# Attention scores of a head pair as three half-height products in place of two full-height ones, with the copy of k between partitions left out

## The chip, the cores and the metric

The kernel runs on one core of a Trainium2 chip. The metric is the device time of one execution in microseconds (us), taken as the median of the executions timed. Five engines work side by side, each in the order of its own program, and wait for each other through semaphores: TensorE (PE, matrix products; PEld is its loading of the stationary operand), VectorE (DVE), ScalarE (ACT), GpSimd (POOL), and SyncE (SP), which issues most of the DMAs. TensorE writes its results to PSUM, eight banks of 128 partitions by 512 fp32 values; DVE and ACT read them from there.

## The reference

Eight sequences of 256 tokens of width 256 pass one cross-attention layer with 16 heads of width 64 and then one feed-forward layer in which a router picks one of four experts for each token. Only the scores matter here, the fourth line:

```python
q = (xn @ w_q).reshape(B, SQ, NUM_HEADS, DIM_HEAD)
kv = context @ w_kv
k, v = jnp.split(kv, 2, axis=-1)
scores = jnp.einsum('bqhd,bkhd->bhqk', q * SCALE, k)
attn = jax.nn.softmax(scores, axis=-1)
out = jnp.einsum('bhqk,bkhd->bqhd', attn, v).reshape(B, SQ, INNER)
```

SCALE is 64 to the power -0.5, that is 1/8.

## The kernel before

**Numbers in two parts.** To keep fp32 accuracy with one-pass products, an operand x is written as two fp32r values, a high part hi (x rounded) and a low part lo (x minus hi). A product of two such operands is made as hi·hi + hi·lo + lo·hi; the helper `three` (lines 1161 to 1168) does it with three products that add up in one PSUM bank. ACT writes the high parts and DVE, which subtracts, the low parts.

**One pair of heads.** The 64 pairs of heads (8 batches of 8) are numbered u; hp is the number of the pair within its batch b. The projections of a pair (`project_qk`, line 1170) leave q in columns 0 to 255 and k in columns 256 to 511 of one PSUM bank; head 0 of the pair has partitions 0 to 63, head 1 has 64 to 127. ACT (`qk_high`, line 637) and DVE (`qk_low`, line 849) move them to SBUF in a stacked form. For head j the tile q_st (`qst`, line 287) holds the high part of q on the head's own half of the partitions and the low part on the other half. The tile k_mv (`kmv`, line 290) holds, on the head's own half, the high part of k (part 0) and its low part (part 1); two DMAs for each pair (`dup` in SP's program, line 366) copy both to the other half. A product over all 128 partitions with k's high part then gives hi·hi + lo·hi, and one with k's low part hi·lo + lo·lo, so that `scores` makes a head's 256 by 256 scores with four products of 256 columns, two for each half t of the queries:

```python
q = qst(slot, j)[:, t * P:(t + 1) * P]
mm(s_ps[j][:, t * S:(t + 1) * S], q, kmv(slot, j, 0), start=True, stop=False)
last = mm(s_ps[j][:, t * S:(t + 1) * S], q, kmv(slot, j, 1), start=False, stop=True)
```

These are lines 1198 to 1200: eight products for a pair, and each head has a PSUM bank of its own (s_ps). `qk_high` issues four ACT instructions of 64 partitions by 256, and `qk_low` four such DVE instructions.

**After the scores.** DVE takes the row maxima (`maxima`, line 860), ACT the exponentials and their sums (`exponentials`, line 646), DVE the inverse sums (line 867), POOL the normalised weights (`normalise`, line 502). PE transposes these (`transpose_p`, line 1203), ACT copies them out of PSUM (line 657), and `attend` (line 1214) multiplies by v. `attend` works in fp32 and with stationary operands of 64 columns: head 0 writes partitions 0 to 63 and head 1 partitions 64 to 127 of one bank, and the products of the two heads are issued in turn.

**Order of the work.** It is written out by hand in one `body` of each engine, called for every batch; batches 1 to 6 are three passes of a loop of two. In PE's body (line 1276) step hp does `transpose_p` of pair u-1, then `scores` of pair u+1, then, by hp, one of the batch's other jobs (the projection of v for hp 3 to 6, half of the output projection for hp 1 and 2, the rank of the router's choice for hp 7), then `attend` of pair u-1 and `project_qk` of pair u+4. In 19 of the 64 pairs `attend` follows `scores` at once. Transposes of the next x, of the next context and of the feed-forward input, and the v, router and rank jobs use one shared PSUM bank (m_ps) in turn: each waits until DVE or ACT has emptied it (semaphore m_free). DVE's body (line 965) does, in step hp: `out_low` of pair u-2, both `maxima` of pair u+1, `qk_low` of pair u+3, the inverse sums of head 0, the copy of v or of the ranks out of m_ps, the inverse sums of head 1, and parts of the layer norms (`norm_b`, `norm_c`, whose result xn PE transposes at hp 3) and of the router. ACT's body (line 686) does `out_high`, both copies of transposed weights, `qk_high` of pair u+3, the exponentials of pair u+1. SP's body (line 378) waits for `qk_low` and issues the two DMAs of `dup` for pair u+3; at hp 1 it also loads the context of batch b+2. PE waits for these DMAs (semaphores dup_done, lines 1266 and 1303) ahead of `scores`, and each head's `scores` waits for the exponentials of the same head of the pair ahead.

Of the kernel before, what the change touches and what calls it, by code (L numbers as in the profile page):

```python
# [4 lines left out]
F32 = mybir.dt.float32  # L5
# [12 lines left out]
P = 128  # L18
# [3 lines left out]
HP = H // 2  # L22
# [16 lines left out]
def attention_and_routed_ffn(nc, x, ctx, gamma, beta, w_q, w_kv, w_out, b_out, gate,  # L39
# [3 lines left out]
    with es:  # L43
# [26 lines left out]
        def a_sb(name, shape, dt=F32):  # L70
            return phase_a.enter_context(nc.sbuf_tensor(name, shape, dt))
# [9 lines left out]
        q_st = a_sb("q_st", [P, QS * 2 * S], F32R)  # L81
        k_mv = a_sb("k_mv", [P, QS * 2 * 2 * S], F32R)
# [106 lines left out]
        dup_done = [sem(f"dup_done{n}") for n in range(QS)]  # L189
# [97 lines left out]
        def qst(slot, j):  # L287
            return q_st[:, (2 * slot + j) * S:(2 * slot + j + 1) * S]

        def kmv(slot, j, part):  # L290
            c = ((2 * slot + j) * 2 + part) * S
            return k_mv[:, c:c + S]
# [38 lines left out]
        def _(sp):  # L331
# [34 lines left out]
            def dup(u, slot):  # L366

                sp.wait_ge(qk_lo, u + 1)
                for j in range(2):
                    c = (2 * slot + j) * 2 * S  # L370
                    sp.dma_start(k_mv[half(1 - j), c:c + 2 * S].bitcast(F32),
                                 k_mv[half(j), c:c + 2 * S].bitcast(F32)).then_inc(dup_done[slot], 16)

            dup(0, 0)
            dup(1, 1)
            dup(2, 2)

            def body(b, p, b_half):
                u0 = 8 * b
                for hp in range(HP):  # L380
                    if not is_last(b) or hp + 3 < HP:
                        dup(u0 + hp + 3, (hp + 3) % QS)
                    if hp == 1 and not (isinstance(b, int) and b >= B - 2):

                        sp.wait_ge(m_done, job(b, "pc") + 1)
                        nb = b + 2
                        src = ctx[nb] if isinstance(b, int) else ctx[bass.ds(nb, 1)].rearrange("o r d -> (o r) d")
                        sp.dma_start(c_in[:, :].rearrange("p (t d) -> p t d", d=D),
                                     src.rearrange("(t p) d -> p t d", p=P)).then_inc(c_sem, 16)
# [230 lines left out]
        def _(act):  # L620
            a = nc.scalar

            def split_hi(c, arrived):
                if arrived is not None:
                    act.wait_ge(arrived, 16)
                a.activation(chunk(w_hi, wo_hi, c), w1_raw[:, c * CH:(c + 1) * CH], ACT.Copy).then_inc(whi_done, 1)
# [10 lines left out]
            def qk_high(u, slot):  # L637

                act.wait_ge(qk_done, u + 1)
                for j in range(2):  # L640
                    a.activation(qst(slot, j)[half(j), :], qk_ps[slot % 2][half(j), 0:S], ACT.Copy, scale=SCALE)  # L641
                for j in range(2):
                    last = a.activation(kmv(slot, j, 0)[half(j), :], qk_ps[slot % 2][half(j), S:2 * S], ACT.Copy)  # L643
                last.then_inc(qk_hi, 1)
# [119 lines left out]
        def _(dve):  # L764
# [34 lines left out]
            def split_lo(c):  # L799
                dve.wait_ge(whi_done, SPLIT.index(c) + 1)  # L800
                v.tensor_tensor(chunk(w_lo, wo_lo, c), w1_raw[:, c * CH:(c + 1) * CH],
                                chunk(w_hi, wo_hi, c).bitcast(F32), ALU.subtract).then_inc(wlo_done, 1)
# [46 lines left out]
            def qk_low(u, slot):  # L849
                dve.wait_ge(qk_hi, u + 1)  # L850
                for j in range(2):

                    v.scalar_tensor_tensor(out=qst(slot, j)[half(1 - j), :], in0=qk_ps[slot % 2][half(j), 0:S], scalar=SCALE,  # L853
                                           in1=qst(slot, j)[half(j), :].bitcast(F32), op0=ALU.mult, op1=ALU.subtract)
                for j in range(2):
                    last = v.tensor_tensor(kmv(slot, j, 1)[half(j), :], qk_ps[slot % 2][half(j), S:2 * S],  # L856
                                           kmv(slot, j, 0)[half(j), :].bitcast(F32), ALU.subtract)
                last.then_inc(qk_lo, 1)
# [299 lines left out]
        def _(pe):  # L1158
# [36 lines left out]
            def scores(u, slot, j):  # L1195
                wait(pe, exp_done, 2 * (u - 1) + j + 1)
                for t in range(TB):
                    q = qst(slot, j)[:, t * P:(t + 1) * P]
                    mm(s_ps[j][:, t * S:(t + 1) * S], q, kmv(slot, j, 0), start=True, stop=False)  # L1199
                    last = mm(s_ps[j][:, t * S:(t + 1) * S], q, kmv(slot, j, 1), start=False, stop=True)  # L1200
                last.then_inc(s_done, 1)
# [64 lines left out]
            pe.wait_ge(dup_done[0], 32)  # L1266
            scores(0, 0, 0)
            scores(0, 0, 1)
# [7 lines left out]
            def body(b, p, b_half):  # L1276
# [7 lines left out]
                for hp in range(HP):  # L1284
# [15 lines left out]
                    if not (last and hp == HP - 1):  # L1300
                        slot = (hp + 1) % QS

                        pe.wait_ge(dup_done[slot], 32 * (b * (HP // QS) + (hp + 1) // QS + 1))
                        scores(u + 1, slot, 0)
                        scores(u + 1, slot, 1)
# [143 lines left out]
```

## Time and profile before

| what | us |
|---|---|
| three timed executions | 632.27, 634.36, 634.92 |
| their median | 634.36 |
| span of the profiled execution, first to last instruction | 631.2 |
| what the median has beyond this span | 3.2 |

| engine | busy, us | share of the span |
|---|---|---|
| PE | 549.6 | 87% |
| DVE | 471.1 | 75% |
| ACT | 362.2 | 57% |
| POOL | 251.2 | 40% |

The profiled execution has a span of 631.2 us; its own time with what lies around the span is not given on the page, so the 3.2 us between span and median stand for that. The attention of the eight batches fills the span from about 26 to 455 us; a stretch in which the last batch's tokens are routed follows, to 493 us, and then the experts, to the end. Busy time of PE is counted to the modelled end of each product. Since products overlap, one of 256 columns may be shown with 0.28 us although the next one starts 0.12 us after it: it is the distance between starts that tells what a product costs, and an idle time of PE is counted only from the modelled end.

### The profile page before, as it was taken

What the parts mean: (1) busy time and instruction counts of PE and PEld (TensorE: products, weight loads), DVE (VectorE), ACT (ScalarE), POOL (GpSimd) and SP (SyncE); (2) the same over time, 40 slices, a digit from 0 to 9 for tenths busy, and PEclk for the clock granted to TensorE, in tenths of its full rate; (3) what the DMA queues carried; (4) which work ended last, traced back from release to release, by engine and by line L of the source; (5) the groups of instructions that cost most, each with busy time, mean ns of one, the idle gap of its engine ahead of it and who ended that gap; (6) DMA issues with size and microseconds to landing.
All of it is one profiled execution on the core that took longest, in us unless ns stands there. A gap on an engine that the chain in (4) does not pass through costs nothing.

```text
span 631.2 us, 13339 instructions
## 1 busy us (share of the span) xinstructions
PE 549.6 (87%) x3946; PEld 472.0 (75%) x3947; DVE 471.1 (75%) x1125; ACT 362.2 (57%) x1083; POOL 251.2 (40%) x302
## 2 busy tenths in 40 slices
PE   1779999999979999998999999898850799999995
PEld 1668887878868777886887787787640598988995
DVE  5598789799777979987797998877559855555543
ACT  3876887686675668667577867776780112112111
POOL 2465343443443334434333543443667123223222
PEclk9999999999998999999799999999875699999999
DMA  8622641121212112121211211225940111111100
GB/s 287 194 61 89 205 126 34 45 59 51 52 44 59 33 34 67 50 50 36 65 36 34 67 33 34 50 54 173 312 141 17 34 35 34 42 36 39 36 26 15
DMA packets 29988, 45.62 MB, mean 72 GB/s; under 512 B 4335, under 2 KB 18032, under 8 KB 29808
## 3 DMA queue, kind: packets, MB, share of 16 engines
q1 hardware_dynamic: 22912, 30.87, 18.3%
q10 hardware_dynamic: 5344, 9.96, 4.7%
q0 software_dynamic: 1680, 4.22, 1.9%
q8 instruction: 16, 0.26, 0.2%
q14 instruction: 36, 0.29, 0.1%
HBM read 22.06 MB, written 6.60 MB: 45 GB/s over the span
## 4 chain that ended last, share of the span: by engine, by line
PE 55%; DVE 23%; issue 9%; ACT 9%; DMA 2%; POOL 1%; DVEq 0%; SPq 0%; POOLq 0%; ACTq 0%
PE bank L1165 12%; PE bank L1167 11%; PE bank L1166 11%; PE bank L1222 6%; PE bank L1210 5%; DVE xn L792 3%; DVE neg_max L863 3%; ACT p_sb L651 3%; DVE q_st L853 3%; PE bank L1383 3%; DVE k_mv L856 2%; PE bank L1199 2%; PE bank L1200 2%; PE bank L1191 2%; ACT q_st L641 2%
## 5 line engine op out<-in xcount | busy, mean ns | idle before, releaser
L507 POOL TENSOR_TENSOR p_sb<-p_sb,inv_sum 128x512 f32<-128x512 f32 x128 | 132.2, 1054 | 202.4 <-DVE inv_sum L870 202.3
L659 ACT ACTIVATE pt_sb<-bank 128x512 f32<-128x512 f32 x128 | 69.8, 598 | 95.9 <-PE bank L1210 95.9
L651 ACT ACTIVATE p_sb<-bank,neg_max 128x256 f32<-128x256 f32 x256 | 117.7, 472 | 12.3 <-DVE neg_max L863 11.1
L863 DVE TENSOR_REDUCE neg_max<-bank 128x2 f32<-128x512 f32 x128 | 82.1, 683 | 24.7 <-PE bank L1200 24.4
L1222 PE MATMUL bank<-pt_sb,v_sb 128*64 128x256 f32 x512 | 72.9, 407 | 16.0 <-DVE o_lo L876 15.0
L755 ACT ACTIVATE h1t_hi<-bank 128x512 fp32r<-128x512 f32 x38 | 20.8, 596 | 102.6 <-PE bank L1383 102.6
L1199 PE MATMUL bank<-k_mv,q_st 128*128 128x256 f32 x256 | 69.0, 303 | 2.6 <-DMA k_mv<-k_mv 2.6
L1210 PE MATMUL bank<-ident,p_sb 128*128 128x128 f32 x512 | 68.2, 277 | 0.0
L853 DVE SCALAR_TENSOR_TENSOR q_st<-bank,q_st 64x256 fp32r<-64x256 f32 x128 | 54.1, 422 | 14.7 <-ACT k_mv L643 12.8
L1200 PE MATMUL bank<-k_mv,q_st 128*128 128x256 f32 x256 | 63.6, 281 | 0.0
L1222 PEld LDWEIGHTS bank<-pt_sb,v_sb 128*64 128x64 f32 x512 | 33.0, 141 | 40.6 <-issue 29.5
L1210 PEld LDWEIGHTS bank<-ident,p_sb 128*128 128x128 f32 x512 | 59.3, 144 | 1.1 <-issue 1.1
L856 DVE TENSOR_TENSOR k_mv<-bank,k_mv 64x256 fp32r<-64x256 f32 x128 | 54.0, 422 | 1.7
L611 POOL DMA_INDIRECT out_x<-y_sb,idx x19 | 19.0, 1001 | 85.5 <-DVE y_sb L1124 85.5
L651 ACT ACTIVATION_READ_ACCUMULATOR p_sb<-bank,neg_max 128x1 f32 x256 | 51.9, 203 | 0.0
L1199 PEld LDWEIGHTS bank<-k_mv,q_st 128*128 128x128 f32 x256 | 48.5, 190 | 2.8 <-DMA k_mv<-k_mv 2.8
L641 ACT ACTIVATE q_st<-bank 64x256 fp32r<-64x256 f32 x128 | 48.1, 376 | 3.3 <-PE bank L1167 2.0
L643 ACT ACTIVATE k_mv<-bank 64x256 fp32r<-64x256 f32 x128 | 48.5, 379 | 1.5
L1200 PEld LDWEIGHTS bank<-k_mv,q_st 128*128 128x128 f32 x256 | 48.7, 190 | 0.0
L1165 PE MATMUL bank<-xt_hi,w_hi 128*128 128x256 f32 x128 | 43.4, 339 | 2.6 <-DVE ct_lo L832 1.5
L1165 PEld LDWEIGHTS bank<-xt_hi,w_hi 128*128 128x128 f32 x128 | 25.3, 198 | 24.4 <-issue 21.8
L1165 PE MATMUL bank<-w_hi,h1t_hi 128*128 x152 | 42.3, 279 | 1.1 <-DVE h1t_lo L1108 1.1
(147 smaller groups left out, 1502.7 us busy)
## 6 DMA issues: line engine op xcount, KB each, us to landing
k_mv<-k_mv SPq DMA_DIRECT2D x128, 128.0 KB, 2.3
w_lo<-in_we ACTq DMA_DIRECT2D x4, 1024.0 KB, 5.3
w_lo<-in_we ACTq DMA_DIRECT2D x1, 4096.0 KB, 14.2
xg<-expert_rows SPq DMA_DIRECT2D x19, 129.5 KB, 2.1
c_in<-in_ctx SPq DMA_DIRECT2D x8, 256.0 KB, 2.8
expert_rows<-xn SPq DMA_DIRECT2D x5, 388.5 KB, 4.4
x_all<-in_x SPq DMA_DIRECT2D x1, 1792.0 KB, 11.6
x_all<-in_be ACTq DMA_DIRECT2D x1, 1536.0 KB, 7.5
```

Of the source, the lines that this page charges most:

```text
L507: g.tensor_tensor(pv, pv, rs, ALU.mult).then_inc(norm_done, 1)
L651: last = a.activation(p_sb[:, (slot * TB + t) * S:(slot * TB + t + 1) * S], s_ps[j][:, t * S:(t + 1) * S], ACT.Exp, bias=neg_max[:, slot * ...
L659: a.activation(pt_sb[:, j * TB * S:(j + 1) * TB * S], t_ps[j][:, :], ACT.Copy).then_inc(pt_done, 1)
L853: v.scalar_tensor_tensor(out=qst(slot, j)[half(1 - j), :], in0=qk_ps[slot % 2][half(j), 0:S], scalar=SCALE, in1=qst(slot, j)[half(j), :].b ...
L863: v.tensor_reduce(neg_max[:, slot * TB:(slot + 1) * TB], s_ps[j][:, :].rearrange("p (t k) -> p t k", t=TB), AX.X, ALU.max, negate=True).th ...
L1165: mm(outp, lh, rh, start=first and k == 0, stop=False)
L1166: mm(outp, lh, rl, start=False, stop=False)
L1167: last = mm(outp, ll, rh, start=False, stop=final and k == n - 1)
L1199: mm(s_ps[j][:, t * S:(t + 1) * S], q, kmv(slot, j, 0), start=True, stop=False)
L1200: last = mm(s_ps[j][:, t * S:(t + 1) * S], q, kmv(slot, j, 1), start=False, stop=True)
L1210: last = nc.tensor.transpose(t_ps[j][:, kt * S + t * P:kt * S + (t + 1) * P], p_sb[:, c:c + P], ident[:, :])
L1222: last = mm(o_ps[half(j), 0:S], v_sb[:, c:c + DH], pt_sb[:, (j * TB + kt) * S:(j * TB + kt + 1) * S], start=(kt == 0), stop=(kt == TB - 1))
```

## The change

The tiles q_st and k_mv give way to qk_hi_sb and qk_lo_sb, which hold q and k of a pair side by side in the layout of the PSUM bank: head 0 on partitions 0 to 63, head 1 on 64 to 127. ACT writes the high parts of a pair with one instruction of 128 by 512, and DVE the low parts with one. The factor SCALE moves into the high and low parts of w_q, which are made once at the start. SP's `dup`, its 128 DMAs and the semaphores dup_done are gone; PE waits for `qk_low` itself. `scores` makes hi·hi, hi·lo and lo·hi with products over 64 partitions, head 0 on the lower half of the partitions and head 1 on the upper half, in turn: twelve products for a pair. They wait for the exponentials of both heads of the pair ahead.

```diff
+        qk_hi_sb = a_sb("qk_hi_sb", [P, QS * 2 * S], F32R)
+        qk_lo_sb = a_sb("qk_lo_sb", [P, QS * 2 * S], F32R)
...
+        def q_of(w, slot, j, t):
+            c = 2 * slot * S + t * P
+            return w[half(j), c:c + P]
+
+        def k_of(w, slot, j):
+            c = (2 * slot + 1) * S
+            return w[half(j), c:c + S]
...
-                for hp in range(HP):
-                    if not is_last(b) or hp + 3 < HP:
-                        dup(u0 + hp + 3, (hp + 3) % QS)
-                    if hp == 1 and not (isinstance(b, int) and b >= B - 2):
+                if not (isinstance(b, int) and b >= B - 2):
...
-                a.activation(chunk(w_hi, wo_hi, c), w1_raw[:, c * CH:(c + 1) * CH], ACT.Copy).then_inc(whi_done, 1)
+                a.activation(chunk(w_hi, wo_hi, c), w1_raw[:, c * CH:(c + 1) * CH], ACT.Copy,
+                             scale=SCALE if c < CK else 1.0).then_inc(whi_done, 1)
...
-                for j in range(2):
-                    a.activation(qst(slot, j)[half(j), :], qk_ps[slot % 2][half(j), 0:S], ACT.Copy, scale=SCALE)
-                for j in range(2):
-                    last = a.activation(kmv(slot, j, 0)[half(j), :], qk_ps[slot % 2][half(j), S:2 * S], ACT.Copy)
-                last.then_inc(qk_hi, 1)
+                a.activation(qk_pair(qk_hi_sb, slot), qk_ps[slot % 2][:, :], ACT.Copy).then_inc(qk_hi, 1)
...
+                if c < CK:
+                    v.scalar_tensor_tensor(out=chunk(w_lo, wo_lo, c), in0=w1_raw[:, c * CH:(c + 1) * CH], scalar=SCALE,
+                                           in1=chunk(w_hi, wo_hi, c).bitcast(F32), op0=ALU.mult,
+                                           op1=ALU.subtract).then_inc(wlo_done, 1)
...
+                v.tensor_tensor(qk_pair(qk_lo_sb, slot), qk_ps[slot % 2][:, :],
+                                qk_pair(qk_hi_sb, slot).bitcast(F32), ALU.subtract).then_inc(qk_lo, 1)
...
+            def scores(u, slot):
+
+                pe.wait_ge(qk_lo, u + 1)
+                wait(pe, exp_done, 2 * u)
+                parts = ((qk_hi_sb, qk_hi_sb), (qk_hi_sb, qk_lo_sb), (qk_lo_sb, qk_hi_sb))
                 for t in range(TB):
+                    for n, (qw, kw) in enumerate(parts):
+                        for j in range(2):
+                            last = mm(s_ps[j][:, t * S:(t + 1) * S], q_of(qw, slot, j, t), k_of(kw, slot, j),
+                                      start=(n == 0), stop=(n == 2))
+                            if t == TB - 1 and n == 2:
+                                last.then_inc(s_done, 1)
...
-            pe.wait_ge(dup_done[0], 32)
-            scores(0, 0, 0)
-            scores(0, 0, 1)
+            scores(0, 0)
```

`qk_pair(w, slot)` is the 512 columns of a slot, q and then k.

## Rows read from the trace of the kernel before

**Rows 1.** The page's head: span and instructions of the core.

```profile
span 631.2 us, 13339 instructions
```

**Rows 2.** One pass of the loop: busy us of PE, PEld, DVE, ACT, POOL; PE clock.

```profile
127.20:238.50 111.30, 103.36 (x770) 87.62 (x769) 93.06 (x237) 77.40 (x245) 44.99 (x50) 0.97 0.20 48
```

**Rows 3.** Waits of PE: total us, times, longest.

```profile
PE bank L1222 <- DVE o_lo L876: 15.0, 7, 3.8
PE bank L1191 <- DVE xn L792: 14.3, 8, 10.3
PE bank L1191 <- DVE v_sb L838: 5.5, 7, 1.7
...
PE bank L1199 <- DMA k_mv<-k_mv: 2.6, 1, 2.6
PE bank L1191 <- DVE rkc L920: 1.9, 5, 0.4
```

**Rows 4.** Groups by line: count, busy us, mean ns, idle before.

```profile
L1222 PE MATMUL bank<-pt_sb,v_sb 128*64 128x256 f32 x512 | 72.9, 407 | 16.0 <-DVE o_lo L876 15.0
...
L853 DVE SCALAR_TENSOR_TENSOR q_st<-bank,q_st 64x256 fp32r<-64x256 f32 x128 | 54.1, 422 | 14.7 <-ACT k_mv L643 12.8
...
L856 DVE TENSOR_TENSOR k_mv<-bank,k_mv 64x256 fp32r<-64x256 f32 x128 | 54.0, 422 | 1.7
...
L641 ACT ACTIVATE q_st<-bank 64x256 fp32r<-64x256 f32 x128 | 48.1, 376 | 3.3 <-PE bank L1167 2.0
L643 ACT ACTIVATE k_mv<-bank 64x256 fp32r<-64x256 f32 x128 | 48.5, 379 | 1.5
...
L832 DVE TENSOR_TENSOR ct_lo<-bank,ct_hi 128x512 fp32r<-128x512 f32 x8 | 5.5, 692 | 0.7 <-ACT ct_hi L630 0.5
...
L630 ACT ACTIVATE ct_hi<-bank 128x512 fp32r<-128x512 f32 x8 | 4.8, 603 | 2.8 <-PE bank L1191 2.8
```

**Rows 5.** Timeline, from the transposed weights through the scores of one pair.

```profile
223.87 1.04 PE L1210 MATMUL bank<-ident,p_sb 128*128 128x128 f32 x8
...
224.66 0.36 PE L1199 MATMUL bank<-k_mv,q_st 128*128 128x256 f32 x1
224.74 0.19 PEld L1200 LDWEIGHTS bank<-k_mv,q_st 128*128 128x128 f32 x1
...
225.69 0.39 PE L1165 MATMUL bank<-w_hi,ct_hi 128*128 128x512 f32 x1
```

**Rows 6.** The same timeline, PE just ahead of `attend` and just behind it.

```profile
226.62 0.39 PE L1166 MATMUL bank<-w_lo,ct_hi 128*128 128x512 f32 x1
...
226.85 0.39 PE L1167 MATMUL bank<-w_hi,ct_lo 128*128 128x512 f32 x1
...
228.40 0.28 PE L1166 MATMUL bank<-xt_lo,w_hi 128*128 128x256 f32 x1
```

**Rows 7.** Narrow windows within this `attend`: its first four products, its last two.

```profile
227.17 0.65 PE L1222 MATMUL bank<-pt_sb,v_sb 128*64 128x256 f32 x4
...
227.87 0.39 PE L1222 MATMUL bank<-pt_sb,v_sb 128*64 128x256 f32 x2
228.18 0.39 PE L1165 MATMUL bank<-xt_hi,w_hi 128*128 128x256 f32 x1
```

**Rows 8.** The same timeline, DVE from the maxima to the copy of v.

```profile
225.41 1.29 DVE L863 TENSOR_REDUCE neg_max<-bank 128x2 f32<-128x512 f32 x2 [0.33 <-PE bank L1200]
...
227.05 0.86 DVE L853 SCALAR_TENSOR_TENSOR q_st<-bank,q_st 64x256 fp32r<-64x256 f32 x2 [0.35 <-ACT k_mv L643]
...
228.81 0.17 DVE L870 RECIPROCAL inv_sum<-row_sum 128x2 f32<-128x2 f32 x1
...
229.01 0.69 DVE L838 COPY v_sb<-bank 128x512 f32<-128x512 f32 x1
```

**Rows 9.** Timeline, last exponential of a pair and the next pair's scores.

```profile
247.96 0.21 ACT L651 ACTIVATION_READ_ACCUMULATOR p_sb<-bank,neg_max 128x1 f32 x1
...
248.76 0.36 PE L1199 MATMUL bank<-k_mv,q_st 128*128 128x256 f32 x1
```

More of the change, by code:

```diff
@@ L80, in attention_and_routed_ffn @@
         wo_lo = a_sb("wo_lo", [P, (WCH - CO) * CH], F32R)
-        q_st = a_sb("q_st", [P, QS * 2 * S], F32R)
-        k_mv = a_sb("k_mv", [P, QS * 2 * 2 * S], F32R)
+        qk_hi_sb = a_sb("qk_hi_sb", [P, QS * 2 * S], F32R)
+        qk_lo_sb = a_sb("qk_lo_sb", [P, QS * 2 * S], F32R)
         v_sb = a_sb("v_sb", [P, 2 * TB * CH])
@@ L188, in attention_and_routed_ffn @@
         qk_done, qk_hi, qk_lo = sem("qk_done"), sem("qk_hi"), sem("qk_lo")
-        dup_done = [sem(f"dup_done{n}") for n in range(QS)]
         s_done, mx_done, exp_done, norm_done = sem("s_done"), sem("mx_done"), sem("exp_done"), sem("norm_done")
@@ L285, in stage_col, with qk_pair @@
             return stage[:, p * TB * RW:(p + 1) * TB * RW].rearrange("p (t k) -> p t k", t=TB)[:, :, k:k + 1]
[L287 to L292, printed above, removed]
+        def q_of(w, slot, j, t):
[4 more added lines that the diff above has]
+            return w[half(j), c:c + S]
+        def qk_pair(w, slot):
+            return w[:, 2 * slot * S:2 * (slot + 1) * S]
         def o_cols(p, hp):
@@ L364, in _ @@
                          ctx[1].rearrange("(t p) d -> p t d", p=P)).then_inc(c_sem, 16)
-            def dup(u, slot):
-                sp.wait_ge(qk_lo, u + 1)
-                for j in range(2):
[L370 to L376, printed above, removed]
-            def body(b, p, b_half):
-                u0 = 8 * b
-                for hp in range(HP):
-                    if not is_last(b) or hp + 3 < HP:
-                        dup(u0 + hp + 3, (hp + 3) % QS)
-                    if hp == 1 and not (isinstance(b, int) and b >= B - 2):
[L385 to L389, printed above, removed]
+            def body(b, p, b_half):
+                if not (isinstance(b, int) and b >= B - 2):
+                    sp.wait_ge(m_done, job(b, "pc") + 1)
+                    nb = b + 2
+                    src = ctx[nb] if isinstance(b, int) else ctx[bass.ds(nb, 1)].rearrange("o r d -> (o r) d")
+                    sp.dma_start(c_in[:, :].rearrange("p (t d) -> p t d", d=D),
+                                 src.rearrange("(t p) d -> p t d", p=P)).then_inc(c_sem, 16)
             body(0, 0, 0)
@@ L639, in qk_high @@
                 act.wait_ge(qk_done, u + 1)
-                for j in range(2):
-                    a.activation(qst(slot, j)[half(j), :], qk_ps[slot % 2][half(j), 0:S], ACT.Copy, scale=SCALE)
-                for j in range(2):
-                    last = a.activation(kmv(slot, j, 0)[half(j), :], qk_ps[slot % 2][half(j), S:2 * S], ACT.Copy)
-                last.then_inc(qk_hi, 1)
+                a.activation(qk_pair(qk_hi_sb, slot), qk_ps[slot % 2][:, :], ACT.Copy).then_inc(qk_hi, 1)
             def exponentials(u, par, j):
@@ L800, in split_lo @@
                 dve.wait_ge(whi_done, SPLIT.index(c) + 1)
-                v.tensor_tensor(chunk(w_lo, wo_lo, c), w1_raw[:, c * CH:(c + 1) * CH],
-                                chunk(w_hi, wo_hi, c).bitcast(F32), ALU.subtract).then_inc(wlo_done, 1)
+                if c < CK:
+                    v.scalar_tensor_tensor(out=chunk(w_lo, wo_lo, c), in0=w1_raw[:, c * CH:(c + 1) * CH], scalar=SCALE,
+                                           in1=chunk(w_hi, wo_hi, c).bitcast(F32), op0=ALU.mult,
+                                           op1=ALU.subtract).then_inc(wlo_done, 1)
+                else:
+                    v.tensor_tensor(chunk(w_lo, wo_lo, c), w1_raw[:, c * CH:(c + 1) * CH],
+                                    chunk(w_hi, wo_hi, c).bitcast(F32), ALU.subtract).then_inc(wlo_done, 1)
             def norm_a(b):
@@ L850, in qk_low @@
                 dve.wait_ge(qk_hi, u + 1)
[L851 to L858, printed above, removed]
+                v.tensor_tensor(qk_pair(qk_lo_sb, slot), qk_ps[slot % 2][:, :],
+                                qk_pair(qk_hi_sb, slot).bitcast(F32), ALU.subtract).then_inc(qk_lo, 1)
             def maxima(u, par, j):
@@ L1193, in transposes @@
                 last.then_inc(m_done, 1)
-            def scores(u, slot, j):
-                wait(pe, exp_done, 2 * (u - 1) + j + 1)
+            def scores(u, slot):
+                pe.wait_ge(qk_lo, u + 1)
+                wait(pe, exp_done, 2 * u)
+                parts = ((qk_hi_sb, qk_hi_sb), (qk_hi_sb, qk_lo_sb), (qk_lo_sb, qk_hi_sb))
                 for t in range(TB):
[L1198 to L1201, printed above, removed]
+                    for n, (qw, kw) in enumerate(parts):
[4 more added lines that the diff above has]
+                                last.then_inc(s_done, 1)
             def transpose_p(u, par, j):
@@ L1300, in body @@
                     if not (last and hp == HP - 1):
[L1301 to L1305, printed above, removed]
+                        scores(u + 1, (hp + 1) % QS)
                     if hp == 0 and first:
```

## Prediction, made before the change was run

> **What bounds the kernel now.** I read the views from coarse to fine. The page gives the span, 631.2 us [rows 1]; the median of the timed runs, 634.36, is 3.2 above it, so I sum on the span and add 3.2. The stretches show that in one pass of the loop (two batches, 111.30 us) PE is busy for 103.36 us at a granted clock of 0.97, DVE for 93.06 and ACT for 77.40 [rows 2]: PE is close to full, and DVE is the next. The waits of PE then say what its few holes are [rows 3]: in the batches they end on DVE, on the low part of the output (o_lo), the normalised x (xn), the copy of v and the copy of the ranks (rkc), and once, at the start, on the DMA that copies k. So two questions decide: does the new form of the scores cost PE more or less time, and how much earlier does DVE reach the work that PE waits for? "Slower" or "faster" below 0.5% (3.2 us) is what a measurement of this kernel can hardly tell from no change.
>
> **PE, the scores.** Before, the eighth transposed tile starts at about 224.64 (eight records from 223.87, 0.11 apart), the eight products of the scores follow, and the next job starts at 225.69 [rows 5]: 1.05 us after the last transpose's start, that is 8 x 0.12 and the transpose's own 0.11. After, there are twelve products of the same 256 columns. What they cost depends on whether the two heads, on different halves of the rows, run side by side. No row shows two halves of the rows. The nearest is `attend`, which puts its two heads on two halves of the columns: its last two products together take 0.39 us [rows 7], and a single one has a mean of 0.407 [rows 4], so two of them run at the same time. Four of them end at 0.65, so the second pair began 0.26 after the first; from there to the last pair, 227.43 to 227.87, is two steps of 0.22. I take side by side for the scores too: six steps of 0.12, 0.72 us in place of 0.96. The bounds are 0.72 and, one after the other, 12 x 0.12 = 1.44.
>
> A change of the array's form costs something besides. At `attend` the product ahead of it starts at 226.85 and would be done in 0.23 (its neighbour's step, 226.62 to 226.85) [rows 6], but `attend` starts at 227.17: 0.09 lost. On the way out the last pair starts at 227.87, needs 0.22, and the next job starts at 228.18 [rows 7]: 0.09 lost; and its second product comes 0.22 after the first [rows 6] where 0.12 is usual: 0.10 lost, a weight load that nothing covers. I charge the scores the same, 0.09 + 0.10 on the way in (a load of 128 columns) and 0.19 on the way out. From the last transpose's start that makes 0.11 + 0.19 + 0.72 = 1.02, which is 0.03 less than before, and 0.19 more where another full-height job follows. `attend`, which follows directly in 19 of the 64 pairs, pays for its own entry today. Sum: 45 x 0.16 - 19 x 0.03 = 6.6, so **+6 us** on PE. Bounds: with no price for the change of form, 64 x (0.72 - 0.96) = -15; one after the other, +6 + 64 x 0.72 = +52.
>
> The Trainium skill (TensorEngine Tiling, "Key Properties") says that a change of the tiling mode drains TensorE. The trace agrees at `attend` with its 0.09 in and 0.09 out; no row shows it for halves of the rows, where by that rule my +6 holds rather than -15.
>
> **ACT and DVE.** For a pair ACT has four instructions of 376 and 379 ns, 1.51 us, and gets one of 128x512, for which the copy of the context stands: 603 ns [rows 4]. That is 0.91 us less, 58 us over 64 pairs. DVE has four of 422 ns, 1.69 us, and gets one of 692 [rows 4]: 1.00 less, 64 us. Neither engine is the bound, so only what PE waits for counts. In a pair of the loop DVE starts the maxima at 225.41, `qk_low` at 227.05 after a wait of 0.35 for ACT, the inverse sum at 228.81 and the copy of v at 229.01 [rows 8]. After, both heads' scores end together, so the maxima start some 0.4 later (the scores' last product against the fourth of eight), at 225.8, and end at 227.1; ACT is done long before, `qk_low` ends at 227.8, the copy of v starts at about 228.05: 0.95 earlier. The exponentials, which the inverse sum needs, start after the first maximum at 226.5 and no longer behind four ACT instructions, so they don't hold it.
>
> What this gives back [rows 3], adding to each idle time 0.16, since idle counts from a modelled end (0.28 long, 0.12 apart): the copy of v, seven waits of 5.5, of which six of 0.63 go, 6 x 0.79, and 0.95 of the longest, 5.7 us in all; xn without its first wait of 10.3, seven of 0.57, all gone, 5.1 us; the ranks and o_lo stand in one DVE chain at each of seven batch borders and come 0.95 earlier there, 6.6 us. What is late next at the borders is still o_lo: its waits of up to 3.8 shrink, since most of them is not DVE's instructions. Sum **-17.4 us**.
>
> **The start, and what costs nothing.** The first scores wait 2.6 us, with the 0.16, for the DMAs of k; they go. What is late next is `qk_low` of the first pair, which gets 1.9 us faster with ACT's part. **-3 us.** SP loses 128 DMAs; its context load no longer queues behind those of two pairs, and PE never waited for it in these rows. The new wait for both heads' exponentials is ahead of `scores` with all of PE behind it; the exponentials end at 248.17 and the next scores start at 248.76 [rows 9], and they come earlier, so I price it at nothing; without that cover it would be one head's two exponentials at most. The new wait for `qk_low` replaces a later one. The factor in w_q sits in eight instructions at the start that keep their sizes: nothing.
>
> **Sum.** 631.2 + 3.2 + 6 - 17.4 - 3 = 619.8: **620 us**, 2.3% under the median.
>
> **Rivals.** (1) *In turn*: the two halves don't run side by side, and the change does not do what it says. PE pays up to +52, gets the same 20.4 back, and the time is 634.4 + 52 - 20.4 = 666; if only the weight loads go one after the other, at the 0.11 of the transposes' steps [rows 5], 12 x 0.11 = 1.32 in place of 0.72 gives 658. It decides from a step of 0.16 for a pair of products: there PE's loss eats the 20.4. For it: PE is the bound, and no row shows halves of the rows. Against it: `attend` overlaps two halves of the columns almost fully [rows 7]. The Trainium skill (TensorE: Matmul & The Clock Gate, "The mechanism") says that a weight load overlaps products in flight only on other rows, which would leave each new pair's loads uncovered. The trace disagrees for the full-height scores: the load at 224.74 runs under the product of 224.66 to 225.02 on the same rows [rows 5]. Chance 0.24.
>
> (2) *Free change of form*: the array's form changes at no cost. -15 in place of +6: 599. Against it stand the 0.09 and 0.10 of `attend`. Chance 0.14.
>
> (3) *Partly side by side*: a third of the overlap is lost, steps of 0.16, 64 x 6 x 0.04 = +15: 635, no difference. The Trainium skill (TensorE: Matmul & The Clock Gate, "Measured speedup vs the span model") has 3.07 times for four row tiles; by that share my estimate for two tiles would be a step of 0.15. `attend` with its 0.39 for two speaks against it. Chance 0.10.
>
> **How the numbers follow.** My forecast has 0.52, with a range of its own from 612 to 628: the price of a form change halved or raised by half (6 us), the waits given back to 17.4 plus or minus 5. Half of rival 2 lies under 600 and about half of rival 1 over 658; with both left out, the range from 600 to 658 holds some 0.8. Faster: 0.52 + 0.14 and a third of rival 3, 0.69; slower 0.24 and a little of rival 3, 0.25; the same 0.06.
>
> **What would show it.** The products of `scores` start in pairs less than 0.02 us apart, with 0.12 from pair to pair; starts 0.12 apart one by one mean rival 1. Ahead of the first pair and behind the last stand 0.1 to 0.2 us of PE time that nothing covers; without them, rival 2. `qk_high` has 64 instructions near 603 ns and `qk_low` 64 near 692. PE's waits for v_sb, xn and rkc are almost gone and those for o_lo are 1 us shorter at most borders; if they stand, something other than DVE's load made them. The prediction is wrong if PE's time per pass doesn't rise by 1.5 to 2 us, or if another wait takes the place of those removed.

## The result, and the profile after

The median fell from 634.64 us (632.27 to 634.96, four runs) to **604.45 us** (600.38 to 605.10, four runs): a ratio of 0.952, with an interval from 0.949 to 0.956. The forecast had 620, the range 600 to 658. The sign was right, but the gain is 30 us where I had worked out 14: twice as much. The time lies in the wide range and outside the forecast's own, 612 to 628; the wide one reaches down to it because of rival 2, whose mechanism the rows below refute, so that is luck. The profiled execution has a span of 603.4 us, 27.8 less than before [rows 1].

The page after: the head, two engines' busy lines, and the queues that bring in instructions (packets, MB, share).

```profile
span 603.4 us, 13331 instructions
...
PE 546.0 (90%) x4202; PEld 456.8 (76%) x4203; DVE 389.9 (65%) x933; ACT 305.7 (51%) x891; POOL 250.4 (42%) x302
...
q8 instruction: 35, 0.57, 0.4%
q14 instruction: 13, 0.11, 0.1%
```

Before, the same two queues read as follows; they become the main clue below.

```profile
q8 instruction: 16, 0.26, 0.2%
q14 instruction: 36, 0.29, 0.1%
```

The waits of PE after, columns as in [rows 3]:

```profile
PE bank L1174 <- DVE xn L776: 10.3, 1, 10.3
...
PE bank L1210 <- DVE o_lo L859: 3.6, 2, 3.2
PE bank L1174 <- issue: 2.5, 2, 1.5
...
PE bank L1186 <- ACT p_sb L635: 0.3, 1, 0.3
```

Against [rows 3], the waits for v_sb, rkc and the DMA of k are gone, and of those for xn only the first, at the start, is left. All that was forecast. But o_lo went from 15.0 to 3.6, and of that 3.2 is one wait in the first batch: at the batch borders almost nothing is left, where the forecast had left most of it. A line is new: twice PE waited for nothing that the profile shows ("issue").

Stretches after, columns as in [rows 2]: from the first batches to the first border, and a whole pass of the loop from border to border.

```profile
80.00:121.00 41.00, 41.00 (x338) 33.56 (x334) 28.27 (x73) 24.01 (x75) 16.99 (x20) 1.00 0.00 1
...
223.40:325.30 101.90, 100.90 (x834) 82.73 (x832) 71.77 (x188) 63.21 (x197) 44.58 (x50) 1.00 0.04 12
```

A pass took 111.30 us and takes 101.90; PE is without a hole but for 1.00 us, and the granted clock is 1.00. PE is now the bound in the plain sense; DVE fell from 93.06 to 71.77.

Groups after, columns as in [rows 4]: the two new copies, and the scores' products.

```profile
L840 DVE TENSOR_TENSOR qk_lo_sb<-bank,qk_hi_sb 128x512 fp32r<-128x512 f32 x64 | 43.5, 679 | 2.1 <-ACT qk_hi_sb L628 2.1
...
L1186 PE MATMUL bank<-qk_hi_sb 64*128 64x256 f32 x256 | 42.6, 329 | 0.3 <-ACT p_sb L635 0.3
L628 ACT ACTIVATE qk_hi_sb<-bank 128x512 fp32r<-128x512 f32 x64 | 38.7, 605 | 1.9 <-PE bank L1150 1.9
```

679 and 605 ns, against 692 and 603 in the forecast.

The timeline of PE after, one pair (start, us, engine, line), the answer to [rows 5]:

```profile
202.23 1.03 PE L1198 MATMUL bank<-ident,p_sb 128*128 128x128 f32 x8
203.20 0.38 PE L1186 MATMUL bank<-qk_hi_sb 64*128 64x256 f32 x2
203.42 0.28 PE L1186 MATMUL bank<-qk_lo_sb,qk_hi_sb 64*128 64x256 f32 x2
203.54 0.28 PE L1186 MATMUL bank<-qk_hi_sb,qk_lo_sb 64*128 64x256 f32 x2
...
203.89 0.28 PE L1186 MATMUL bank<-qk_hi_sb,qk_lo_sb 64*128 64x256 f32 x2
204.10 0.50 PE L1148 MATMUL bank<-w_hi,ct_hi 128*128 128x512 f32 x1
204.44 0.40 PE L1149 MATMUL bank<-w_lo,ct_hi 128*128 128x512 f32 x1
```

The "x2" are the two heads, which start some 3 ns apart. The eighth transpose starts at about 203.00 and is done in 0.11, so 0.09 is lost ahead of the first pair. From the second pair on the step is 0.12. The first takes 0.22, so 0.10 is lost; the last starts at 203.89, needs 0.12 and is followed at 204.10, so 0.09 is lost; the next job's second product comes 0.34 after its first, where 0.23 is usual, so 0.11 is lost. From the first of the eight transposes to the next job it is 1.87 us, against 1.82 in [rows 5], and with the 0.11 the pair costs 0.16 more. That is the forecast's number for a pair that a full-height job follows. Over 62 of the 64 pairs in the two traces these distances add up to less: 37 pairs followed by a projection cost 0.15 more each, the 6 followed by the ranks 0.04 less, and the 19 followed by `attend`, where it doesn't wait, 0.05 less. That makes some 4.4 us on PE where the forecast had worked out 6.6.

**Where the other time came from.** DVE copies the ranks once per batch (rkc, 130.6 to 473.5 before, 123.0 to 445.4 after, eight times each). The distances of these copies cut the run into batches. In the table, "turn" is an interval in which the loop goes from one pass to the next. The rows between are experiments, told below.

| us | to the first copy | batch | turn | batch | turn | batch | last | behind it |
|---|---|---|---|---|---|---|---|---|
| before | 130.6 | 52.9 | 58.4 | 52.9 | 59.0 | 52.9 | 44.6 | 22.2 |
| before, DVE's loop written out | 131.6 | 52.6 | 52.7 | 52.6 | 52.7 | 52.5 | 44.4 | 22.3 |
| changed, `qk_low` in four | 129.4 | 52.9 | 56.2 | 52.9 | 56.4 | 52.9 | 45.0 | 22.3 |
| changed, DVE's count kept | 123.4 | 50.8 | 53.7 | 50.8 | 53.4 | 50.8 | 44.0 | 22.3 |
| changed | 123.0 | 50.4 | 52.1 | 50.4 | 51.6 | 50.4 | 44.2 | 23.4 |
| changed, PE's loop written out | 123.4 | 50.4 | 50.8 | 50.4 | 50.7 | 50.4 | 43.8 | 20.7 |

From before to changed: 7.6 us up to the first copy, 2.5 in each of five batches (12.5), and what a turn costs beyond a batch fell from 5.5 + 6.1 to 1.7 + 1.2, which is 8.7 more. The end gives back 0.8, which makes 28.0; what follows the eighth copy is 0.3 longer, and the span is 27.8 shorter. The end is not the scores' doing: there PE waits 2.7 us for another of DVE's results in both kernels (the router's `hot`), and behind that wait the granted clock differs, 0.76 over 7 us before (450.5 to 457.5) and 0.51 after (420.9 to 427.9).

What happened at a turn before, in the timeline (DVE, then PE):

```profile
185.87 0.28 PE L1200 MATMUL bank<-k_mv,q_st 128*128 128x256 f32 x1
189.42 0.42 DVE L876 TENSOR_TENSOR o_lo<-bank,o_hi 128x256 fp32r<-128x256 f32 x1 [3.20 <-issue]
189.99 1.97 PE L1222 MATMUL bank<-pt_sb,v_sb 128*64 128x256 f32 x8 [3.84 <-DVE o_lo L876]
```

The stretches of before around it, columns as in [rows 2]:

```profile
186.00:190.00 4.00, 0.16 (x4) 0.04 (x2) 0.76 (x4) 1.88 (x5) 2.03 (x2) 0.76 0.12 45
190.00:192.50 2.50, 2.50 (x11) 1.42 (x12) 2.43 (x6) 2.03 (x9) 0.00 (x0) 0.50 0.13 45
```

DVE stood still for 3.20 us without waiting for anything that the profile shows, PE stood behind it for 3.84, and then the granted clock was 0.50 (1.2 GHz): `attend` took 1.97 us instead of 1.08. At both turns the clock was 0.50 for 6.8 us (188.1 to 194.9 and 300.7 to 307.5). DVE's two stops, and two shorter ones of ACT at the same places, stand in the waits of before as

```profile
DVE o_lo L876 <- issue: 6.3, 2, 3.2
...
ACT o_hi L665 <- issue: 1.7, 2, 0.9
```

After, the place of the first turn reads:

```profile
174.32 0.28 PE L1150 MATMUL bank<-ct_hi,w_lo 128*128 128x256 f32 x1
176.09 0.66 PE L1174 MATMUL bank<-ident,c_in 128*128 128x128 f32 x4 [1.49 <-issue]
176.63 0.42 DVE L859 TENSOR_TENSOR o_lo<-bank,o_hi 128x256 fp32r<-128x256 f32 x1 [0.41 <-issue]
```

DVE's stop is 0.41 now, ACT's is gone, and it is PE that stops, for 1.49. The transfers of instructions give a clue. In a pass of the loop before (191 to 290 us), the queue line reads

```profile
q14 instruction: 5, 0.04, 0.1%
```

and no q8 stands there; in the same stretch after, there is no q14, and

```profile
q8 instruction: 9, 0.15, 0.6%
```

So before, in every pass, instructions were fetched in packets of 8 KB (0.04 MB in 5), and after in packets of 16 KB on another queue (0.15 MB in 9). DVE's body of a pass and ACT's are 48 instructions shorter after (three for each of 16 pairs) and PE's is 64 products longer. My theory from here on: DVE's long body had to be fetched again in every pass, with a stop at the turn, and the short one has not; PE's is the other way round. The Trainium skill (Runtime: NRT & Kernel Launch, "Instruction fetch mechanics") says that a taken branch to code outside the small window of loaded instructions has to wait for a DMA. The two profiles agree, with 3.20 and 0.41 us of DVE.

### The profile page after: what moved, and what is told of

Read it like the earlier page. It is cut to its first block, busy times and chain, and to the rows that moved or that the text cites. A ratio compares the mean times of both kernels' runs of the same rounds, so it can differ in the third digit from the quotient of the medians.

```text
span 603.4 us, 13331 instructions
## 1 busy us (share of the span) xinstructions
PE 546.0 (90%) x4202; PEld 456.8 (76%) x4203; DVE 389.9 (65%) x933; ACT 305.7 (51%) x891; POOL 250.4 (42%) x302
## 2 busy tenths in 40 slices
DMA packets 19744, 28.95 MB, mean 48 GB/s; under 512 B 2287, under 2 KB 15984, under 8 KB 19568
## 4 chain that ended last, share of the span: by engine, by line
PE 86%; DVE 7%; ACT 2%; issue 2%; POOL 1%; DMA 1%; POOLq 0%; SPq 0%; DVEq 0%; ACTq 0%
PE bank L1148 19%; PE bank L1149 16%; PE bank L1150 16%; PE bank L1210 10%; PE bank L1186 9%; PE bank L1198 9%; PE bank L1365 3%; PE bank L1174 2%; DVE g_ex L1049 2%; PE bank L1232 1%; ACT p_sb L635 1%; DMA w_lo<-in_w_q 1%; POOL w_lo L511 1%; PE bank L1345 1%; DVE neg_max L846 1%
## 5 line engine op out<-in xcount | busy, mean ns | idle before, releaser
L1210 PE MATMUL bank<-pt_sb,v_sb 128*64 128x256 f32 x512 | 71.2, 400 | 4.3 <-DVE o_lo L859 3.6
L739 ACT ACTIVATE h1t_hi<-bank 128x512 fp32r<-128x512 f32 x38 | 20.7, 596 | 103.0 <-PE bank L1365 103.0
L840 DVE TENSOR_TENSOR qk_lo_sb<-bank,qk_hi_sb 128x512 fp32r<-128x512 f32 x64 | 43.5, 679 | 2.1 <-ACT qk_hi_sb L628 2.1
L1186 PE MATMUL bank<-qk_hi_sb 64*128 64x256 f32 x256 | 42.6, 329 | 0.3 <-ACT p_sb L635 0.3
L1149 PE MATMUL bank<-w_lo,h1t_hi 128*128 x152 | 42.0, 276 | 0.0
L1150 PE MATMUL bank<-w_hi,h1t_lo 128*128 x152 | 42.0, 276 | 0.0
L628 ACT ACTIVATE qk_hi_sb<-bank 128x512 fp32r<-128x512 f32 x64 | 38.7, 605 | 1.9 <-PE bank L1150 1.9
L1148 PE MATMUL bank<-wo_hi,o_hi 128*128 128x256 f32 x128 | 38.5, 301 | 0.0
L1150 PE MATMUL bank<-ct_hi,w_lo 128*128 128x256 f32 x128 | 36.7, 287 | 0.0
L1149 PE MATMUL bank<-ct_lo,w_hi 128*128 128x256 f32 x128 | 36.7, 287 | 0.0
```

The source lines that it names most:

```text
L628: a.activation(qk_pair(qk_hi_sb, slot), qk_ps[slot % 2][:, :], ACT.Copy).then_inc(qk_hi, 1)
L840: v.tensor_tensor(qk_pair(qk_lo_sb, slot), qk_ps[slot % 2][:, :], qk_pair(qk_hi_sb, slot).bitcast(F32), ALU.subtract).then_inc(qk_lo, 1)
L1148: mm(outp, lh, rh, start=first and k == 0, stop=False)
L1149: mm(outp, lh, rl, start=False, stop=False)
L1150: last = mm(outp, ll, rh, start=False, stop=final and k == n - 1)
L1186: last = mm(s_ps[j][:, t * S:(t + 1) * S], q_of(qw, slot, j, t), k_of(kw, slot, j), start=(n == 0), stop=(n == 2))
```

## The experiments

The changed kernel was timed with the first series alone. The kernel before was timed again beside each group of experiments (medians 633.1 us for 1 to 4, 632.7 for 5 to 8, 632.1 for 9 and 10), and the ratios are to these; a difference of two or three us between experiments of different groups says little without the trace.

**1. DVE's count of instructions alone.** `qk_low` is cut into four instructions, three of them tiny, so DVE's loop is as long as before while its work hardly grows.

```diff
-                v.tensor_tensor(qk_pair(qk_lo_sb, slot), qk_ps[slot % 2][:, :], ...
+                for a, z in ((0, 506), (506, 508), (508, 510), (510, 512)):
+                    last = v.tensor_tensor(qk_pair(qk_lo_sb, slot)[:, a:z], ...
```

> The changed kernel, with DVE's one instruction for the low parts of a pair cut into four of 506, 2, 2 and 2 columns: DVE's program has as many instructions as in the kernel before, but only some 0.3 us more work for a pair. Theory (instruction count): the two turns of the loop cost the kernel before 3.2 us of DVE each because DVE's loop body was too long to stay loaded, and the change shortened it; with the count restored, DVE's instruction queue (q14, 13 packets after, 36 before) fetches again in every pass, DVE idles some 3 us at a turn, PE waits for o_lo there again, and the time rises from 604.5 by 4 to 9 us, to 608 to 613. Rival (DVE's time, or the DMAs of k that are gone): the count does not matter, q14 stays near 13 packets, no wait of PE for o_lo of more than 1 us in the loop, and the time stays within 604 to 606.

Measured: 608.7 us (607.8 to 609.4), ratio 0.964 [0.960, 0.967]. DVE's waits and the queue in this kernel:

```profile
DVE o_lo L861 <- issue: 5.9, 2, 3.1
```

```profile
q14 instruction: 24, 0.20, 0.1%
```

After, they read 0.7 in two and 13 packets. The stop is back, with the fetches, at nearly no work: the number of instructions makes it, not their time. The turns take 2.9 and 2.6 us more than a batch, where the changed kernel has 1.7 and 1.2. That is 2.6 of the 8.7: with its lighter work DVE runs further ahead, PE waits for o_lo at the turns for 1.74 and 1.35 us where before it waited 3.84 and 3.75, and the clock behind it stays at 1.00.

**2. DVE's work too.** `qk_low` in four instructions of 64x256, as before the change.

```diff
+                for n in range(2):
+                    for j in range(2):
+                        s = slice((2 * slot + n) * S, (2 * slot + n + 1) * S)
+                        last = v.tensor_tensor(qk_lo_sb[half(j), s], qk_ps[slot % 2][half(j), n * S:(n + 1) * S], ...
```

> The changed kernel, with the low parts made by four DVE instructions of 64x256 again (1.0 us more for a pair, and the old count). Theory (DVE's work and count were what PE waited for): the waits of PE for xn, v_sb, rkc and o_lo come back, about 20 us by the kernel before's holes and more at the turns of the loop: 616 to 626. Rival (ACT's shorter work or the missing DMAs gave the time back): the waits stay away, 604 to 609.

Measured: 628.6 us (625.0 to 631.4), ratio 0.993 [0.990, 0.997], a little above the expectation. PE's waits of before are back, that for v_sb by half:

```profile
PE bank L1178 <- DVE xn L776: 15.9, 8, 11.3
PE bank L1214 <- DVE o_lo L863: 13.2, 7, 3.1
...
PE bank L1178 <- DVE v_sb L827: 2.5, 7, 1.4
```

A batch takes 52.9 us, as before the change. The turns take 3.3 and 3.5 more, not 5.5 and 6.1: PE waits there for o_lo for 3.08 and 2.92 us, but the clock behind it stays at 1.00. By the ratios, 0.993 here and 0.952 for the change, some 26 of the 30 us hang on DVE's three instructions fewer per pair; all the rest of the change, with DVE left as it was, brings about 4 (2 to 7 by the interval).

**3. The order of the two heads.** Head 0's three products, then head 1's, instead of in turn.

```diff
-                    for n, (qw, kw) in enumerate(parts):
-                        for j in range(2):
+                    for j in range(2):
+                        for n, (qw, kw) in enumerate(parts):
```

> The changed kernel, with the twelve products of a pair in another order: all three of head 0, then all three of head 1, for each half of the queries, so that neighbours are on the same half of the rows and in the same bank. Theory (the heads run side by side only when they alternate): three of each four steps cost a full 0.12 us, ten or so steps in place of six, and as PE is the bound the time rises by 64 x 4 x 0.12 = 31 to 64 x 6 x 0.12 = 46 us, to 635 to 651. Rival (PE reorders products, or the time is not PE's): 604 to 610.

Measured: 602.6 us (602.3 to 605.3), ratio 0.955 [0.951, 0.960]: no different from the change. **My theory fell.** The timeline still has pairs:

```profile
202.39 0.39 PE L1186 MATMUL bank<-qk_hi_sb 64*128 64x256 f32 x2
202.61 0.29 PE L1186 MATMUL bank<-qk_lo_sb,qk_hi_sb 64*128 64x256 f32 x2
202.73 0.29 PE L1186 MATMUL bank<-qk_hi_sb,qk_lo_sb 64*128 64x256 f32 x2
```

The two of a pair start 10 ns apart, though three places apart in the program: head 1's half of the rows does not wait until head 0's earlier products are through. What lets the two heads overlap is which rows they use, not the order in which they are written.

**4. The kernel before, with DVE's loop written out.** Nothing else is changed; DVE has all its instructions, but no turn.

```diff
-            batches(body, dve)
+            for b in range(B):
+                body(b, b % 2, b // 2)
```

> The kernel before, with DVE's loop written out (eight bodies in a row, no branch back), everything else as it was. Theory (the loop's turn costs DVE an instruction fetch): the 3.2 us of DVE at the two turns go, PE's wait for o_lo there falls from 3.8 to about 1 us, and PE's clock does not fall behind it: 2 x (2.8 to 4.4) = 6 to 9 us less than the kernel before, 626 to 629. Rival (the 3.2 us are a wait that the profile does not show, or a fetch that a straight program needs too): 633 to 636.

Measured: 620.6 us (619.8 to 621.4), ratio 0.982 [0.978, 0.987]; the gain is 12 us where I expected 6 to 9. In the table the turns fall from 58.4 and 59.0 to 52.7, nearly the 52.6 of a batch. The stretch behind the first turn's place, columns as in [rows 2]:

```profile
186.70:190.00 3.30, 2.76 (x23) 2.17 (x22) 2.80 (x8) 3.02 (x10) 1.94 (x2) 1.00 0.12 43
190.00:193.00 3.00, 2.78 (x25) 2.30 (x23) 2.96 (x9) 2.98 (x10) 1.60 (x3) 1.00 0.49 130
```

The granted clock is 1.00 where it was 0.50: that is what I had counted too small in the 6 to 9. A loop's turn costs before 3.8 us of waiting and some 2 more of half clock behind it. ACT's stops at the turns are still there (0.89 and 1.05 us), and they cost nothing.

**5. The changed kernel, with PE's loop written out** (the same edit as in 4, for PE).

> The changed kernel, with PE's loop written out (eight bodies in a row, no branch back). Theory (a loop body that no longer stays loaded costs its engine a fetch at each turn): after the change it is PE whose instruction queue (q8, 16 packets before, 35 after) fetches in every pass, and PE idles 1.5 and 1.0 us at the two turns for no other engine; a straight program is fetched ahead, so these go: 2 to 4 us less than the changed kernel's 604.5, 600 to 602.5. Rival (a straight program waits for its fetches too, or the holes are something else): 604 to 607.

Measured: 600.5 us (600.0 to 601.2), ratio 0.950 [0.946, 0.954]; span 598.8 against 603.4. The two "issue" waits of 2.5 us are gone, and the turns are a batch long but for 0.4, although q8 still brings 30 packets (35 in the changed kernel): the stop belongs to the turn and not to the fetching as such. Up to the seventh copy of the ranks 2.1 of the 4.6 us are gained, all of it in the turns; 2.7 are in the table's last column, where the clock behind the wait for `hot` stays at 1.00 this time (419.2 to 426.2), and that is not shown to come from the edit. The intervals of this ratio and the change's overlap. Between kernels without such stops, 4 and 5, the change is worth 20 us (620.6 to 600.5).

**6. ACT's part undone.** `qk_high` in four instructions of 64x256, cut as in 2.

> The changed kernel, with the high parts made by four ACT instructions of 64x256 again (0.9 us more of ACT for a pair). Theory (what PE waited for was DVE; ACT had room): the exponentials end some 0.6 us later, the inverse sums and the copies of v and of the ranks with them; a part of PE's waits for v_sb and rkc comes back, at most 13 waits of 0.5 us and one of 1 at the start: 605 to 612. Rival (ACT's relief was worth as much as DVE's): 618 to 628.

Measured: 608.9 us (608.0 to 609.8), ratio 0.964 [0.959, 0.969]. It costs 4.5 us over the changed kernel, by waits of PE that stay short:

```profile
PE bank L1214 <- DVE o_lo L863: 5.2, 5, 3.2
...
PE bank L1214 <- ACT pt_sb L647: 1.6, 4, 0.7
...
PE bank L1190 <- ACT p_sb L639: 1.3, 5, 0.5
```

ACT's stop at the turns is back as well, and with it packets on q14:

```profile
ACT o_hi L653 <- issue: 2.1, 2, 1.2
```

```profile
q14 instruction: 24, 0.20, 0.1%
```

DVE's stop stays at 0.41 here. So q14 brings the instructions of ACT as well as DVE's, and each of the two makes about half of its fall from 36 packets to 13. The turns take 1.6 and 1.2 us more than a batch, as in the changed kernel: ACT's stop costs nothing there, and what counts in the change is DVE's.

**7. The price of a change of form.** The product of v (`project_v`) moves behind `attend`, so that `attend` follows the scores directly in more pairs.

```diff
-                    if hp in (3, 4):
-                        project_v(job(b, f"v1{'ab'[hp - 3]}"), 1, hp - 3, p)
...
                     if not (first and hp == 0):
                         attend(u - 1, (hp - 1) % HP)
+                    if hp in (3, 4):
+                        project_v(job(b, f"v1{'ab'[hp - 3]}"), 1, hp - 3, p)
```

> The changed kernel, with the projection of v moved behind attend in PE's order, so that attend follows the scores directly in 30 more pairs and the array's form changes twice less per pair. Theory (a way out to a full-height product costs 0.09 and an uncovered load of 0.10): 30 x 0.19 = 6 us less, less what attend then waits for the transposed weights (ACT's copies): 598.5 to 603. Rival (the change of form is free, or attend waits for ACT's copies for as long as the projection had covered): 604 to 612.

Measured: 601.5 us (599.1 to 601.7), ratio 0.950 [0.946, 0.954]; span 600.0, so 3.4 less. Part of the saving goes into new waits for o_lo, as `attend` comes earlier: 5.0 us in 8, against 3.6 in 2. The intervals of this ratio and the change's overlap too; a batch is 49.9 us long in place of 50.4.

**8. What side by side is worth.** Both heads take the same half of the rows: head 1's scores are computed from head 0's q and k.

```diff
-            return w[half(j), c:c + P]
+            return w[half(0), c:c + P]
...
-            return w[half(j), c:c + S]
+            return w[half(0), c:c + S]
```

> The changed kernel, with both heads' products made from the lower half of the partitions: the scores of head 1 are computed from head 0's q and k, everything else is done as before. Theory (two products run side by side only because they lie on different halves of the rows; the order in which they are issued, head by head or in turn, does not matter since each half takes its own next product): nothing is left to run side by side, twelve steps of 0.12 in place of six, 64 x 0.72 = 46 us more on PE, which is the bound: 640 to 652. Rival (the array overlaps any two 64-row products, or the scores' products are not what PE's time is made of): 604 to 612.

Measured: 649.0 us (648.8 to 650.0), ratio 1.027 [1.022, 1.032]. The timeline:

```profile
216.47 0.50 PE L1186 MATMUL bank<-qk_hi_sb 64*128 64x256 f32 x2
216.81 0.39 PE L1186 MATMUL bank<-qk_lo_sb,qk_hi_sb 64*128 64x256 f32 x2
217.04 0.40 PE L1186 MATMUL bank<-qk_hi_sb,qk_lo_sb 64*128 64x256 f32 x2
```

Here "x2" are two products one after the other, 0.23 to 0.24 for both, where the halves need 0.12: on two halves the overlap is whole. It is worth 44.5 us over the changed kernel's time, and without it the change would have been slower than before: rival 1 had its mechanism and its sign right.

**9. The DMAs back.** SP gets its 128 transfers of 128 KB again, on a spare tile that nobody reads (`spare`); PE waits for none.

```diff
+            def dup(u, n, before):
+                sp.wait_ge(qk_lo, u + 1)
...
+                for j in range(2):
+                    sp.dma_start(spare[half(1 - j), (1 + n) * 2 * S:(2 + n) * 2 * S],
+                                 spare[half(j), 0:2 * S]).then_inc(moved[n], 16)
```

> The changed kernel (604.4 us), to which SP's 128 transfers of 128 KB are given back: they copy halves of a spare tile that nobody reads, and SP waits for the same instruction of VectorE as before. My theory: of the change's gain the transfers carry only the start's wait of 2.6 us (which does not come back here, as TensorE waits for none of them), and beside it they cost nothing: 603 to 606 us. The rival: transfers in flight slow the rest, the fetches of instructions and of weights first of all, and part of the 30 us came from their going: 608 us or more, with longer waits in the chain of waits at the loop turns.

Measured: 602.6 us (601.2 to 605.8), ratio 0.954 [0.950, 0.957], with 45.75 MB moved in place of 28.95; that is 0.4 us below the range I expected. The transfers cost nothing beside their wait at the start; the rival falls.

**10. Both improvements**, 5 and 7 in one kernel.

> The changed kernel with TensorE's loop written out (alone: 600.5 us against 604.4) and the product of v moved behind attend, so that attend stands next to the scores (alone: 601.5 us). My theory: one takes away the engine's own stops at the loop turns, the other a change of form in each pair, which are different microseconds, so the gains add up: 604.4 - 3.9 - 3.0 = 597.5, so 596.5 to 599 us. The rival: the second kernel's waits for o_lo (5.0 us) stand where the first's stops were taken out, and the gains overlap: 600 to 601.5 us.

Measured: 599.0 us (598.0 to 600.1), ratio 0.948 [0.945, 0.951]. The span is 596.2, 7.2 under the change, where 4.6 and 3.4 would add up to 8.0; o_lo is waited for ten times now, 5.8 us. Up to the seventh copy of the ranks, before the end's clock comes in, it gains 4.9 us, where 5 and 7 have 2.1 and 3.9 there: the two add up in part. By the times alone, whose intervals overlap with those of 5 and 7, it is not settled. It is the fastest kernel of the study.

## Why the prediction was half right

**What held.** The scores on PE: side by side at 0.12, with 0.09 and 0.10 lost on the way in, 0.09 and 0.11 on the way out, and 0.16 for a pair; the sign of the +6 stands, its size over all pairs is nearer 4. The Trainium skill (TensorEngine Tiling (Array Packing), "Key Properties") says that a change of the tiling mode drains TensorE; the 0.09 ahead of the first pair and the 0.09 behind the last agree. Right besides: ACT's and DVE's new durations; the waits for xn, the copy of v and the ranks, which went; the DMAs at nothing (experiment 9); the new wait for the exponentials, 0.3 us once. Rival 1 was the right thing to fear (experiment 8), and rivals 1 and 3 are out by the 0.12. Rival 2's 599 lies near the measured time by luck: the change of form does cost. (The prediction's sum as written comes to 620.0, not 619.8; its forecast is the same.)

**The step that failed** is the one on the borders: "What is late next at the borders is still o_lo: its waits of up to 3.8 shrink, since most of them is not DVE's instructions." The long ones were not instructions in work, but they were instructions in number. I saw a wait of 3.8 us that 0.95 us of DVE's time could not explain, put the rest down as something that stays, and did not ask what DVE did in it. DVE's own waits in the trace of before show it: 3.20 us of "issue" just at the turn of the loop. So the turns were forecast like any batch and gave 8.7 us more. Experiment 4 shows the cause: without DVE's turn the 11.6 us beyond a batch are gone. Experiment 1 shows that the number of instructions brings the stop back, and with it 2.6 of the 8.7; with DVE's work too (experiment 2) it is 3.9. What is left goes with the half clock, which stood behind the turns of before and of no other kernel here; why it fell there and not behind the 3.08 us of experiment 2 stays open. One of the prediction's own signs of being wrong came as well: PE's stop of 2.5 us at the turns takes the place of a part of the waits removed.

**Two terms were too small besides.** The prediction counted seven borders with waits for o_lo and the ranks; the trace of before has five. The other two waits for o_lo stand in the first batch, where 3.2 us are still there after, and in the last, where 1.7 us fell to 0.4. By the forecast a batch gains 17.4/7 for the waits less 6/8 for PE, 1.7; it gained 2.5. At a plain border the waits for o_lo, about 1 us each, went wholly, as did those for the ranks, while I had given back 0.95 for both; PE's smaller cost adds to it. Five batches make 4.0. Up to the first copy of the ranks the forecast has 3 + 1.7, and 7.6 came: with the DMA of k (2.6) went the wait for the low part of k (1.1 in the waits of before) and three of 0.3 to 0.6 for v and the transposed weights, which I had not counted. These 2.9, the 4.0 and the 8.7, less some 2 at the end of the run that I forecast to gain and that didn't, make the 13.4 by which the span's gain beats the forecast, to 0.2. The end's own 22.2 to 23.4 goes with the clock behind the wait for `hot`: experiments 3 and 9, with the scores on the same halves, have 22.3.

**A test that was badly chosen.** That PE's time per pass rises by 1.5 to 2 us could not be read from the busy row: that fell from 103.36 to 100.90, since the pass before held a stretch at half clock and each wait has a modelled end in its busy time, which is as far as I can account for it. The timeline showed the term; the sum did not.

## What to carry to other kernels

When an engine that others wait for stands on "issue" at the turn of a loop, look at the instruction queues and at the length of its body: a few instructions fewer, or the loop written out, can be worth more than the work they do. Cut the run at an event that comes once per round and compare the intervals before costing a wait; the turns stood out by 6 us in the profile of before. And an engine close to full gains only what its holes hold, so each hole needs a cause of its own, found on the engine that it waits for.

## What the runs showed of the hardware that I had not expected

- Two products on the two halves of the rows overlap whole, 0.12 for both against 0.23 to 0.24 on one half (experiment 8), and do so in both orders of the program (experiment 3).
- A turn of a loop costs 3.20 us on DVE with its long body and 0.41 with the one that is 48 instructions shorter; on PE up to 1.49 us of idle time with the longer body, and none that the waits show with the shorter; on ACT 0.88 with the longer body (before) and 1.15 in experiment 6, none with the shorter. The packets are of 8 KB on q14, for DVE and ACT, and of 16 KB on q8. ACT's stops, for which PE didn't wait, cost nothing (experiments 4 and 6).
- Behind the 3.84 us in which PE waited at a turn the granted clock was 0.50 (1.2 GHz). Where the same turn was left without DVE's stop (experiment 4) it stayed at 1.00, so a wait's price was half as much again as the wait. Behind the 3.08 us of experiment 2 it stayed at 1.00 too.
